# Joined cosine and sine halves in the tower, the bias product one slot ahead, and leading weights rounded by GpSimd's transfers

## The diff under test

The cosine half and the sine half become one: one VectorE multiply over 2 x 129 elements, one scan over 258, one multiply over 2 x 128. The 129th element ends the first half: act_s holds 1 there, the modulus 0, and the cosine table the sine half's initial value, so that the scan starts the second half with it. GpSimd's multiply of the sine half is gone. The table of moduli is written once by ScalarE. The bias product of a step is issued one slot earlier, at the slot's end, behind its second transpose. ScalarE's 18 roundings are gone: GpSimd issues six transfers from DRAM that write float32r, two behind its last batch of the front and four behind kernel_rstd(1), ahead of slot 0.

```diff
--- before
+++ after
@@ -26,6 +26,7 @@
 ER = E * RK
 AR = ER + E
 WC = AR + L
+HS = H + 1
 WH = WC // 2
 AH = A // 2
 
@@ -98,12 +99,6 @@
 
     for t in range(NL * C + 3):
         run(t, [t - q if 0 <= t - q < NL * C else None for q in range(4)])
-
-
-def leading_in(t):
-
-
-    return {0: [0], 1: [1, 2]}.get(t, [t + 1] if t < 1 + 2 * A else [])
 
 
 def quarters_in(t):
@@ -172,7 +167,7 @@
         ident = held(ctx, "ident", [P, P])
         over_l = held(ctx, "over_l", [P, P])
         rotations = ExitStack()
-        turn_t = held(rotations, "turn_t", [P, 2, NL, H])
+        turn_t = held(rotations, "turn_t", [P, 2, NL, HS])
         cos_t, sin_t = turn_t[:, 0], turn_t[:, 1]
         diag = held(rotations, "diag", [P, NL, D])
         rotations.close()
@@ -224,11 +219,9 @@
         ve = held(ctx, "ve", [P, 2, 2])
         rs = held(ctx, "rs", [P, 2, 2])
         xn = held(ctx, "xn", [P, 2, 2, D])
-        act_s = held(ctx, "act_s", [P, 2, H])
-        uc = held(ctx, "uc", [P, 2, H])
-        us = held(ctx, "us", [P, 2, H])
-        scan_c = held(ctx, "scan_c", [P, 2, H])
-        scan_s = held(ctx, "scan_s", [P, 2, H])
+        act_s = held(ctx, "act_s", [P, 2, HS])
+        uc = held(ctx, "uc", [P, 2, 2, HS])
+        scan = held(ctx, "scan", [P, 2, 2, HS])
         zb = held(ctx, "zb", [P, 2, H])
         hid = held(ctx, "hid", [P, 2, FC, H])
         xz = held(ctx, "xz", [P, 2, D])
@@ -241,6 +234,9 @@
         rsf = held(ctx, "rsf", [P, 2, 2])
         xh = held(ctx, "xh", [P, 2, A, H], F32R)
         xl = held(ctx, "xl", [P, 2, A, H], F32R)
+        both_scans = ExitStack()
+        modulus = held(both_scans, "modulus", [P, NL, 2, HS])
+        both_scans.close()
         h1 = held(ctx, "h1", [P, C, L])
         arc = held(ctx, "arc", [P, 2, AR])
         top = held(ctx, "top", [P, 2, 8])
@@ -280,10 +276,12 @@
 
         (t_bn, t_mv, t_xn, t_tp, t_s) = ([sem(f"t_{n}{w}") for w in "12"] for n in ("bn", "mv", "xn", "tp", "s"))
         t_ve, t_rs = sem("t_ve"), sem("t_rs")
-        (t_uc, t_us, t_sc, t_ss, t_mc, t_ms, t_conv, t_w1, t_hid, t_w2) = (
-            sem("t_" + n) for n in ("uc", "us", "sc", "ss", "mc", "ms", "conv", "w1", "hid", "w2"))
-
-        w_hi, w_lo, w_rest, w_sum, w_sums = (sem("w_" + n) for n in ("hi", "lo", "rest", "sum", "sums"))
+        (t_one, t_mod, t_uc, t_sc, t_ms, t_conv, t_w1, t_hid, t_w2) = (
+            sem("t_" + n) for n in ("one", "mod", "uc", "sc", "ms", "conv", "w1", "hid", "w2"))
+
+        w_lo, w_rest, w_sum, w_sums = (sem("w_" + n) for n in ("lo", "rest", "sum", "sums"))
+        s_lead_o, s_lead_l = sem("s_lead_o"), sem("s_lead_l")
+        s_lead = [sem(f"s_lead{k}") for k in range(A // 2)]
 
         (f_bn, f_mv, f_ve, f_rs, f_xn, f_tp, f_z, f_zl, f_wo, f_x, f_xh, f_xl) = (
             sem("f_" + n) for n in ("bn", "mv", "ve", "rs", "xn", "tp", "z", "zl", "wo", "x", "xh", "xl"))
@@ -432,6 +430,9 @@
             tt(ire, ire, c1, ALU.subtract)
             step(tt(iim, iim, c2, ALU.add))
             step(g.tensor_scalar(iim, iim, -1.0, None, ALU.mult))
+
+            g.tensor_copy(cos_t[:, :, H], iim)
+            g.memset(sin_t[:, :, H:HS], 0.0)
             g.memset(cos_t[:, :, 0:1], 1.0)
             step(g.memset(sin_t[:, :, 0:1], 0.0))
             g.tensor_copy(cos_t[:, :, 1], cr)
@@ -467,12 +468,22 @@
             for i in range(BATCHES - 1):
                 pool.wait_ge(s_dq, 4 * (i + 1))
                 tt(*summed(i), ALU.add).then_inc(s_dvm, 1)
+
+            pool.wait_ge(s_kp, BATCHES)
+            pool.wait_ge(s_turned, len(ON_TENSOR))
+            g.dma_start(woh[:], wout_t).then_inc(s_lead_o, 16)
+            g.dma_start(lbh[:], lora_b).then_inc(s_lead_l, 16)
             kernel_rstd(0)
             kernel_rstd(1)
-
-
-            pool.wait_ge(s_tower, 48)
-            pool.wait_ge(s_turned, len(ON_TENSOR))
+            for k in range(A // 2):
+                g.dma_start(wbh[:, 2 * k:2 * k + 2], wcat_t[:, 2 * k:2 * k + 2]).then_inc(s_lead[k], 16)
+
+
+            pool.wait_ge(s_kve, len(STATISTICS))
+            g.memset(act_s[:, :, H:HS], 1.0).then_inc(t_one, 1)
+            pool.wait_ge(s_rest, 48)
+            for k in range(A // 2):
+                pool.wait_ge(s_wcat[k], 16)
 
             def rest(i):
 
@@ -480,14 +491,14 @@
                 j, quarter = divmod(i, 4)
                 dst, src, hi = ((wol, woraw, woh), (lbl, lbraw, lbh))[j]
                 n = slice(quarter * L // 4, (quarter + 1) * L // 4)
-                pool.wait_ge(w_hi, j + 1)
+                pool.wait_ge((s_lead_o, s_lead_l)[j], 16)
                 tt(dst[:, n], src[:, n], hi[:, n].bitcast(F32), ALU.subtract).then_inc(w_rest, 1)
 
             def rest_chunk(i):
 
                 k, half = divmod(i, 2)
                 n = slice(half * WH, (half + 1) * WH)
-                pool.wait_ge(w_hi, i + 3)
+                pool.wait_ge(s_lead[k // 2], 16)
                 if i == 0:
 
                     pool.wait_ge(w_sum, 2)
@@ -499,11 +510,6 @@
 
             def slot(t, stage):
                 k = stage[1]
-                if k is not None:
-                    c, lay, u = seqs[k]
-                    pool.wait_ge(t_s[0], k + 1)
-                    wait(pool, t_ss, k - 1)
-                    tt(us[:, u], act_s[:, u], sin_t[:, lay], ALU.mult).then_inc(t_us, 1)
                 w = normed(stage)
                 if w is not None:
                     pool.wait_ge(t_ve, t + 1)
@@ -657,21 +663,15 @@
                     act.wait_ge(w_sum, 2)
                     a(wsum[:, LATE_COLUMNS], psum[:, LATE_BANK, :], ACT.Copy, scale=float(L)).then_inc(w_sums, 1)
             a(warm[:], over_l[:, 0:1], ACT.Silu)
-            for k in range(A // 2):
-                act.wait_ge(s_wcat[k], 16)
-            act.wait_ge(s_rest, 48)
-
             act.wait_ge(s_gram, len(STATISTICS))
+
+            act.wait_ge(s_tanh, 1)
+            for l in range(NL):
+                ins = a(modulus[:, l], cols[:, 6, l:l + 1].unsqueeze(2).broadcast_to([P, 2, HS]), ACT.Copy)
+            ins.then_inc(t_mod, 1)
+            act.wait_ge(t_mod, 1)
+            a(modulus[:, :, 0, H], modulus[:, :, 0, 0], ACT.Copy, scale=0.0).then_inc(t_mod, 1)
             act.wait_ge(s_turned, len(ON_TENSOR))
-
-            def leading(i):
-
-
-                k, half = divmod(i - 2, 2)
-                cols_ = slice(half * WH, (half + 1) * WH)
-                dst, src = ((woh[:], woraw[:]) if i == 0 else (lbh[:], lbraw[:]) if i == 1 else
-                            (wbh[:, k, cols_], wraw[:, k, cols_]))
-                nc.scalar.copy(dst, src).then_inc(w_hi, 1)
 
             def slot(t, stage):
                 w = normed(stage)
@@ -690,8 +690,6 @@
 
                         act.wait_ge(t_w1, FC * k + (f + 1 if k < NL * C - 1 else f // 2 * 2 + 2))
                         a(hid[:, u, f], psum[:, bank, at:at + H], ACT.Silu, bias=vec(B1 + lay * FC + f)).then_inc(t_hid, 1)
-                for i in leading_in(t):
-                    leading(i)
                 k = stage[2]
                 if k is not None:
                     c, lay, u = seqs[k]
@@ -703,9 +701,8 @@
                 if k is not None:
                     c, lay, u = seqs[k]
                     act.wait_ge(t_tp[0], k + 1)
-                    wait(act, t_us, k - 1)
                     wait(act, t_uc, k - 1)
-                    a(act_s[:, u], psum[:, 0, 0:H], ACT.Silu, bias=vec(LN1B + lay),
+                    a(act_s[:, u, 0:H], psum[:, 0, 0:H], ACT.Silu, bias=vec(LN1B + lay),
                       scale=vec(LN1W + lay)).then_inc(t_s[0], 1)
                 if t == LAST_PAIR0 + 1:
                     front_z(0)
@@ -996,24 +993,21 @@
                     c, lay, u = seqs[k]
                     if k == 0:
                         dve.wait_ge(s_turned, len(ON_TENSOR))
+                        dve.wait_ge(t_one, 1)
+                        dve.wait_ge(t_mod, 2)
                     dve.wait_ge(t_s[0], k + 1)
-                    tt(uc[:, u], act_s[:, u], cos_t[:, lay], ALU.mult).then_inc(t_uc, 1)
+                    tt(uc[:, u], act_s[:, u].unsqueeze(1).broadcast_to([P, 2, HS]), turn_t[:, :, lay],
+                       ALU.mult).then_inc(t_uc, 1)
                 if k is not None:
-                    modulus = cols[:, 6, lay:lay + 1].broadcast_to([P, H])
                     dve.wait_ge(t_uc, k + 1)
 
                     wait(dve, t_conv, k - 1)
-                    v.tensor_tensor_scan(scan_c[:, u], modulus, uc[:, u], cols[:, 12, lay:lay + 1], ALU.mult,
+                    v.tensor_tensor_scan(scan[:, u].rearrange("p x n -> p (x n)"), modulus[:, lay].rearrange("p x n -> p (x n)"),
+                                         uc[:, u].rearrange("p x n -> p (x n)"), cols[:, 12, lay:lay + 1], ALU.mult,
                                          ALU.add).then_inc(t_sc, 1)
                 if k is not None:
-                    dve.wait_ge(t_us, k + 1)
```

(23 more changed lines are left out.)

## What the kernel has to compute

```python
def reference(x, ...):
    h = s4d_kernel(log_dt, x, B, inv_A_real, A_imag, 1024)      # (32, 128, 1024)
    h = h + tower(layernorm(h), ...)
    h = h + ffn(layernorm(h), ...)
    return h

def tower(x, ...):                     # DEPTH 4, DIM 128, DFF 512
    h = einsum('blv,dv->bld', x, Win) + bin
    for each of the 4 layers:
        y = silu(layernorm(h, ln1_w, ln1_b))
        p = tanh(|z|) * exp(1j * angle(z))          # one complex number for each column
        y = real(conv(y, p ** arange(L)) + last_conv * p ** arange(L) * p)
        h = h + y * sc_lin
        y = layernorm(h, ln2_w, ln2_b)
        h = h + silu(y @ w1.T + b1) @ w2.T + b2
    return layernorm(h) @ Wout.T + bout

def ffn(x, ...):                       # (4096, 1024) tokens in all
    base = x @ W_base.T + b_base
    rw, sel = top_k(x @ W_router.T, 2); rw = softmax(rw)
    w = sum of one_hot(sel) * rw
    lora = einsum(x @ A, w, B) * SCALING            # 8 experts, rank 16
    return base + lora
```

## The kernel as it stood

| | |
|---|---|
| median of 3 runs | 225.45 us (225.1 to 247.21) |
| profiled execution | 225.15 us, span of its slowest core 223.2 us |
| spans of the 8 cores | 219.0 to 223.2 us |
| busy in the span | PE 192.6 us, DVE 179.7, ACT 125.2, POOL 101.7 |
| chain that ended last, by engine | PE 77%, DVE 12%, ACT 5% |
| 90 to 98 us (slots 0 to 2), granted clock 0.59 | PE busy 3.23 us, DVE 5.95, ACT 3.85, POOL 4.94 |
| 102 to 142 us, granted clock 1.00 | PE busy 37.19 us of 40, DVE 36.85, ACT 33.03, POOL 32.97 |
| 150 to 223 us, granted clock 0.99 | PE busy 67.77 us of 73, DVE 53.55, ACT 13.05, POOL 16.60 |
| start of uc in two neighbouring slots | 103.18 and 106.41 us |
| ScalarE's roundings | wbh 16 x 685 ns, woh 1044 ns, lbh 1032 ns |

### Its profile

The page is one execution under the profiler, slowest core; times in us unless marked ns, Lnnn a source line. Parts: engine busy times, 40 slices in busy tenths (PEclk is TensorE's granted clock), DMA queues, the critical chain, the costliest instruction groups (busy, mean ns, idle before and its releaser), DMA issues.

```text
span 223.2 us, 4516 instructions; the slowest of 8 cores (219.0 to 223.2 us)
## 1 busy us (share of the span) xinstructions
PE 192.6 (86%) x1596; PEld 163.4 (73%) x1596; DVE 179.7 (81%) x496; ACT 125.2 (56%) x335; POOL 101.7 (46%) x147
## 2 busy tenths in 40 slices
PE   0376999899999995379999999998999999999992
PEld 0342456756988994268988988887899899899892
DVE  4999999989999734786999999847889786866852
ACT  5999995367868761546888887862250210311000
POOL 7887000445545202654888888895140400410500
PEclk9997999999999999658999999999999999999998
DMA  4999994000000000000000000000000201102002
GB/s 103 290 318 336 286 348 149 0 0 3 3 3 3 0 3 3 0 0 3 0 0 4 0 1 3 0 0 3 1 0 0 97 0 45 52 0 94 1 3 94
DMA packets 5862, 12.55 MB, mean 56 GB/s; under 512 B 592, under 2 KB 3536, under 8 KB 5328
## 3 DMA queue, kind: packets, MB, share of 16 engines
q1 hardware_dynamic: 5840, 12.26, 17.1%
HBM read 10.16 MB, written 2.10 MB: 55 GB/s over the span
## 4 chain that ended last, share of the span: by engine, by line
PE 77%; DVE 12%; ACT 5%; issue 3%; DMA 1%; POOL 1%; POOLq 0%; DVEq 0%; ACTq 0%
PE psum L1345 8%; PE psum L1260 8%; PE psum L1416 7%; PE psum L1417 7%; PE psum L1418 7%; PE psum L1179 7%; PE psum L1352 5%; PE psum L1281 4%; PE psum L1292 3%; ACT zb L700 3%; PE psum L1375 2%; PE psum L1191 2%; PE psum L1192 2%; PE psum L1377 2%; PE psum L1362 2%
## 5 line engine op out<-in xcount | busy, mean ns | idle before, releaser
L1416 PE MATMUL psum<-wbh,xh 128*128 128x324 f32 (+1 forms) x96 | 33.4, 348 | 1.0 <-DVE xl L1080 0.9
L1418 PE MATMUL psum<-wbh,xl 128*128 128x324 f32 (+1 forms) x96 | 32.5, 339 | 0.0
L1417 PE MATMUL psum<-wbl,xh 128*128 128x324 f32 (+1 forms) x96 | 32.5, 339 | 0.0
L469 POOL TENSOR_TENSOR much_d<-much_d 128x480 f32<-128x480 f32 x15 | 18.1, 1207 | 23.4 <-DVE fine_d L324 23.4
L653 ACT ACTIVATE kt<-psum 64x128 f32<-64x128 f32 x62 | 24.2, 390 | 1.8 <-PE psum L1260 0.9
L494 POOL TENSOR_TENSOR wbl<-wraw,wbh 128x580 fp32r<-128x580 f32 x16 | 22.6, 1417 | 5.1 <-DVE scan_s L1016 4.7
L1345 PE MATMUL psum<-zb,w 128*128 128x128 f32 x128 | 19.5, 297 | 3.5 <-ACT zb L700 3.5
L321 DVE TENSOR_TENSOR much_d<-psum,far_d 128x512 f32<-128x512 f32 (+1 forms) x32 | 20.0, 665 | 2.1 <-PE psum L1260 1.8
L1345 PEld LDWEIGHTS psum<-zb,w 128*128 128x128 f32 x128 | 16.3, 199 | 6.9 <-ACT zb L700 6.9
L535 POOL TENSOR_TENSOR rso<-rso,powers 128x1 f32<-128x1 f32 x4 | 2.6, 648 | 39.8 <-DVE rso L1104 39.8
L1260 PEld LDWEIGHTS psum<-much_d,fine_d 128*64 128x64 f32 x512 | 16.2, 138 | 5.8 <-POOL much_d L469 3.7
(11 more groups left out here) (252 smaller groups left out, 478.1 us busy)
## 6 DMA issues: line engine op xcount, KB each, us to landing
wraw<-wcat_t SPq DMA_DIRECT2D x4, 1160.0 KB, 14.4
w<-w_t SPq DMA_DIRECT2D x2, 1024.0 KB, 22.7
out<-h SPq DMA_DIRECT2D x8, 162.0 KB, 3.2
out<-h SPq DMA_DIRECT2D x4, 188.0 KB, 2.4
winm<-win_t SPq DMA_DIRECT2D x1, 512.0 KB, 6.9
woraw<-wout_t SPq DMA_DIRECT2D x1, 512.0 KB, 13.7
lbraw<-lora_b SPq DMA_DIRECT2D x1, 512.0 KB, 13.5
bbase<-bbase_in SPq DMA_DIRECT2D x1, 512.0 KB, 14.2
```

The costliest lines, as they stand in the source:

```text
L1416: mm(dst, xh[:, u, k, :], wbh[:, k, o:o + n], start=(k == 0), stop=False)
L1417: mm(dst, xh[:, u, k, :], wbl[:, k, o:o + n], start=False, stop=False)
L1418: return mm(dst, xl[:, u, k, :], wbh[:, k, o:o + n], start=False, stop=(bank == 4 and k == A - 1))
```

## Measured

New time over old: 1.0091, so slower.

The changed kernel took 227.31 us (median of 10 runs, 226.5 to 228.35), the kernel before 225.17 us beside it. The ratio is 1.0091, with a 95% interval from 1.0069 to 1.0114: slower by 1.6 to 2.6 us, within the 2% band. The forecast was 228.8 us, between 223.5 and 234. A few executions fall into a slower state (247.21 us once for the kernel before, 234.24 and 235.99 us with the transfers alone, 238.19 us with the last multiply split): the medians in us hold them, the ratios and their intervals leave them out.

What follows compares the result with a forecast made beforehand. The prediction took TensorE and VectorE to bind together in the steady slots. From 225.45 us, 3.2 more for the joining, 0.7 less for the last three slots and 0.8 more for the transfers gave 228.8 us, between 223.5 and 234.

Steps and rivals of the forecast that it cites:

- the joining would cost about 0.2 us a slot: In each convolution slot, both halves must be ready before the first product: 1.75 us instead of 1.55, 3.2 us over 16.
- The inner terms: Pieces of the joined slot's 1.75 us: first multiply 0.32 + 0.13, scan 0.56 + about 0.27, last multiply 0.26 + 0.13, handing over 0.1.
- the handing over: Between VectorE's joined last multiply and TensorE's first convolution product: 0.1 us of the 1.75 us.
- the bias product's move gives nothing where VectorE comes last: In slots with a convolution, taking the bias product's 0.22 us from ahead of it is no gain, as VectorE ends last.
- the last three slots give back 0.7 us: The last three slots have no convolution, so the moved bias product saves 0.22 us in each, 0.7 us in all.
- the four transfers ahead of the first slot cost 0.8 us: At the start, GpSimd issues four transfers ahead of slot 0's rs; at an assumed 0.7 us each, 0.8 us more.
- ScalarE's 13 us of roundings were off the path: ScalarE's roundings of 13 us lie off the chain of waits, so removing them is worth almost nothing.
- the main term: The joined halves delay the first convolution product by 0.2 us in each of 16 slots, 3.2 us more.

## Afterwards

### Why the prediction was right, and which of its terms missed

**The main cause.** The change made the kernel slower by 0.9% (227.31 us against 225.17, 1.6 to 2.6 us) because TensorE's cosine product of the convolution starts later after the SiLU output is there: its weight load began 1.50 us behind the first multiply in the kernel before and 1.74 us behind it in the changed one, and a slot went from 3.23 us to 3.43 or 3.44. The joined halves alone, with nothing else of the change, gave a ratio of 1.0096 and slots of 3.44 us; the rest of the change without them gave 0.9975.

Six kernels put the start of that load beside the length of a slot at the full clock:

| kernel | load behind uc | slot |
|---|---|---|
| before | 1.50 us | 3.23 us |
| before, bias product one slot ahead | 1.50 us | 3.23 us |
| changed, last multiply in two | 1.60 us | 3.33 us |
| changed | 1.74 us | 3.44 us |
| before, joined halves alone | 1.74 us | 3.44 us |
| before, first product waiting for both halves | 1.76 us | 3.46 us |

A slot is the load's start and 1.70 to 1.73 us: products, transpose, act_s and back to uc. A later load shows in the slot nearly one for one; the bias product that TensorE no longer does ahead of it does not show.

**That the joining would cost about 0.2 us a slot: right.** The prediction said that both halves have to be ready before the first product, 1.75 us behind uc instead of 1.55. Measured from uc (the first multiply) to the product itself it was 1.74. From the first to the last uc, 15 slots, the medians over the cores went from 50.5 to 53.6 us, and the 16th convolution cost 0.2 us behind that, where the sum had 3.2 for all 16. Of the 3.1 us, 2.4 are twelve full-clock slots of 0.20 us each; 0.5 us stand in the third slot (the first with hidden products, in which the granted clock rises), where the cores of one execution differ by over 1 us. The inner terms were less exact: they add up to 1.77 and not 1.75, the joined scan was put at 0.83 us and took 0.79 to the next start, the joined last multiply at 0.39 and took 0.43, and the handing over was put at 0.1 and took 0.05.

The Trainium skill ("DVE: opcode table, instruction layouts, handler registers and perf-mode slots", section 6) says that the built-in scan program runs at half throughput. The trace agrees in kind: 130 elements more took the first multiply from 292 to 428 ns, 1.05 ns an element, and the scan from 558 ns (the first of the two) or 453 ns (the second) to 755 ns, 1.5 to 2.3 ns an element. The two separate scans overlap: they began 0.49 us apart (103.50 and 103.99) and stood until 104.44, 0.94 us in all. So the joined scan saved VectorE 0.18 us, of which the longer first multiply took 0.14 back, and both multiplied halves were ready 1.69 us behind uc, where the second of the separate ones had been ready at 1.65.

**How the 0.2 us divide.** Before, VectorE multiplied the cosine half while the sine scan ended, and TensorE took it at once. From start to start, in us:

| piece | before | changed | changed, last multiply in two |
|---|---|---|---|
| first multiply | 0.32 | 0.47 | 0.46 |
| scan, or both scans | 0.86 | 0.79 | 0.80 |
| last multiply, up to the load | 0.32 | 0.48 | 0.34 |
| together | 1.50 | 1.74 | 1.60 |

The joined last multiply costs 0.16 us, because TensorE gets the cosine half only with the sine half, and the joined first multiply 0.15 us, because it holds the sine half that GpSimd did; the joined scan gives 0.07 us back. In agreement, the changed kernel with the last multiply in two, cosine first, had slots of 3.33 us and a ratio of 1.0034, about half of the loss. That the first product comes later is enough for a loss of this size: with VectorE's work as before and only TensorE's first product waiting for both halves the kernel took 228.22 us, a ratio of 1.0143. VectorE's busy time hardly changed: 36.9 of 40 us from 102 to 142 us before and 35.6 in the changed kernel, which with the longer slots is 2.98 and 3.06 us a slot.

**That the bias product's move gives nothing where VectorE comes last: right at the full clock.** The chain of waits of the kernel before ran through that product with 0.22 us, so by the chain it was worth 3.5 us. Moved alone it left the slots at 3.23 us. The load already began 0.06 us after the cosine multiply's end, as the prediction had it. A second thing, which the prediction did not have, stood as close: with the bias product out of the way the weight loads of the six outer products still ended only 0.01 us before that load, as they took 0.81 us and not 0.75. The chain names what the profile has last, and here TensorE and VectorE came within less than 0.1 us of each other. Why the ratio is still 0.9964 (0.9943 to 0.9985) is open. The third slot, where the granted clock rises and the pair of products takes 0.43 us and not 0.22, had a median of 3.8 us and not 4.1, but the cores of one execution differ there by more than 1 us.

**That the last three slots give back 0.7 us: wrong.** Only the last two of the 19 slots have no convolution, and nothing came off there. From the last uc to the first product of the last stage it took 12.4 us before, 12.4 with the bias product moved alone, and 12.7 in the changed kernel; 0.2 us of the 0.3 are the last convolution's later load. The chain of waits in the first of these two slots, in the kernel before:

```profile
146.06 0.22 PE psum L1362 x2
146.28 0.67 PE psum L1352 x6
...
147.28 0.40 PE psum L1394 x2
```

and in the changed kernel:

```profile
148.53 0.85 PE psum L1346 x6
...
149.72 0.22 PE psum L1354 x2
149.94 0.28 PE psum L1392 x2
```

The bias product (L1362) is gone from its old place, but the six outer products (L1352, now L1346) take 0.85 us in place of 0.67, and the next step's bias product (L1354) now stands ahead of the last stage's two transposes (L1394, now L1392). From the first hidden product to the end of those transposes it took 2.78 us before and 2.84 us after. The step had taken it that the moved product leaves the chain in these slots and that nothing else fills its place.

**That the four transfers ahead of the first slot cost 0.8 us: the mechanism right, the size too large.** An issue took GpSimd 0.55 us, where 0.7 was assumed without a measured number, and four of them and a small fill ended 0.2 us late for the power operation that the first layer norm waits for. From the layer norm's variance step (the first ve) to the first uc it took 2.8 us instead of 2.5, and 2.6 with the transfers alone. The transfers alone gave a ratio of 0.9993 (0.9965 to 1.0021). That ScalarE's 13 us of roundings were off the path is borne out by the same number and by full-clock slots of 3.23 us.

The Trainium skill ("DMA: Bandwidth & Descriptors", section "SWDGE vs HWDGE vs iDMA") says that a transfer to float32r always converts and has to be issued from GpSimd. The trace agrees with the place: the new 5.80 MB stand under the queue software_dynamic, which the page before has not.

**The sum.** The forecast of 228.8 us was 1.5 us above the time. Of the change itself, the traces show 3.1 us in the slots, 0.3 ahead of them and 0.3 behind: 3.7 us, where the sum had 3.3. That these two are so near is partly luck, since a give-back of 0.7 us that did not come and a cost of the transfers that was put 0.5 us too high nearly cancel. The whole moved by only 1.6 to 2.6 us. In the profiled executions two other stretches make up the difference: the tower began 0.9 us sooner, at 86.7 us and not 87.6, as it also did with nothing changed there (86.5 us with only the first product's wait moved), and the end behind the last product was 3.5 us instead of 4.3. For the second, the joined halves alone had 3.7 us and the other kernels 3.9 to 4.6; whether that belongs to the change or to how stores of the cores fall together was not settled. So the main term held and the rest did not: a give-back that did not come, transfers that cost less, and a shorter start and end that the prediction did not have.

### What to carry to other kernels

Before two independent chains are joined into longer instructions, look at what the consumer takes first, as the joined form hands over the first half only with the second. What is saved on one engine (here 0.18 us of two scans) can be paid back by work that another engine did before (0.14 us for the sine half's first multiply). Where two engines end a wait within 0.1 us of each other, the chain of waits names one, and here taking work from it gave nothing; measure the distance from the loop's start to the instruction that closes it, on both. Busy time taken from an engine beside that distance gave nothing here: 13 us of ScalarE's roundings, handed to transfers alone, gave a ratio of 0.9993. GpSimd's 9 us of sine multiplies were not taken away alone.

### What the runs showed of the hardware that was not expected

GpSimd issued a converting transfer of 1160 KB in 0.55 us and was free again; the data landed 7.6 to 17.7 us later, at up to 304 GB/s over the tower's slots, and the kernel with the transfers alone was not slower (0.9993). Two dependent VectorE instructions stand 0.02 to 0.03 us apart in the chain of waits. Two independent ones overlap: the multiply of 128 elements took 0.26 to 0.29 us, and the next one started after 0.18 to 0.20; of two scans of 0.56 and 0.45 us the second started after 0.49.
